# The last stage of a decoder kernel: chains of layers over two, three and three tiles in place of four and four

### What is the reference?

```python
x = x + retention_stack(layernorm(x), ...)                    # L3_attn: 4 layers in a row
x = x + deformable(ctx_1024, ctx_1024, layernorm(x), ...)     # L3_xattn: sampled lines
x = x + hashed_experts(layernorm(x), ...)                     # L3_ffn: 8 experts, chosen by a hash

# one retention layer, 8 heads of 16; Dm is a causal decay over the positions
h = layer_norm(X); Q, K, V = rotate(h @ Wq), rotate(h @ Wk), h @ Wv
Y = group_norm(((Q @ K.T) * Dm) @ V)
X = X + (silu(h @ Wg) * Y) @ Wo
X = X + gelu(layer_norm(X) @ W1) @ W2

# deformable attention: for each row, 16 heads and 5 samples, a position made from the row itself
q = x @ Wq + bq; pos = own_position + q @ Woff.T + boff       # wrapped and scaled
k_s, v_s = the table's rows at floor(pos) and floor(pos) + 1, mixed by the fraction
out = (softmax(q . k_s) . v_s) @ Wo + bo
```

### What was edited?

The chains become three, over two, three and three tiles. The samples of tiles 0 and 1 are used between chain 1 and chain 2, those of tiles 2 and 3 after chain 2. All operations of a chain take the width of that chain; steps on tiles that a chain does not have are left out (a chain of two tiles has no second pair of scores and no second `norm`, a chain of three has no fourth product). GpSimd waits for an `index` ahead of tiles 0, 2 and 5. The count of `between` products in a layer is as before, and they run in all layers of chain 0 and in layers 2 and 3 of chains 1 and 2. The experts stay in two halves of four tiles. Cut to its core:

```diff
+WIDTHS = [2, 3, 3]
+STARTS = [0, 2, 5]
...
-    out = [("chain", c) for c in range(CHUNKS_OF_T)] + [("post", t) for t in range(CHUNK)]
+    out = [("chain", 0), ("chain", 1), ("post", 0), ("post", 1), ("chain", 2), ("post", 2), ("post", 3)]
     for half in range(CHUNKS_OF_T):
         out.append(("prepare", half))
...
         def slot(c, j):
-            return (CHUNK * c + j) % (CHUNK + 1)
+            return (STARTS[c] + j) % (CHUNK + 1)
...
             for t in range(NT):
-                if t % CHUNK == 0:
-                    pool.wait_ge(vector_done, by_dve("index", t // CHUNK))
+                if t in STARTS:
+                    pool.wait_ge(vector_done, by_dve("index", STARTS.index(t)))
                 if t >= 4:
                     pool.wait_ge(vector_done, by_dve("used", t - 4))
...
                     pe.wait_ge(vector_done, by_dve("prod1", c, i))
-                    scores(1)
+                    if width > 2:
+                        scores(1)
                     weigh(1)
...
                     between(c, i, 4, bank=0)
-                    pe.wait_ge(vector_done, by_dve("y3", c, i))
-                    norm(1)
+                    if width > 2:
+                        pe.wait_ge(vector_done, by_dve(f"y{width - 1}", c, i))
+                        pe.wait_ge(scalar_done, by_act("dev2a", c, i))
+                        norm(1)
...
             def retention(c, i):
-                mine = [X[:, j, :] for j in range(CHUNK)]
+                width = WIDTHS[c]
+                wide = width * P
+                mine = [X[:, j, :] for j in range(width)]
...
-                nc.vector.tensor_scalar(hTc[:], k.ps[:, 4, 0:W], ln[:, 0:1], ln[:, 1:2], ALU.mult, ALU.add).then_inc(vector_done, 1)
+                nc.vector.tensor_scalar(hTc[:, 0:wide], k.ps[:, 4, 0:wide], ln[:, 0:1], ln[:, 1:2], ALU.mult, ALU.add).then_inc(vector_done, 1)
...
-                product(2)
-                product(3)
+                if width > 2:
+                    dve.wait_ge(tensor_done, by_pe("scores1", c, i))
+                    for j in range(2, width):
+                        product(j)
                 gathered_heads(1)
-                gathered_heads(2)
+                if width > 2:
+                    gathered_heads(2)
                 dve.wait_ge(scalar_done, by_act("silu", c, i))
                 scaled(0)
-                gathered_heads(3)
-                scaled(1)
+                if width > 3:
+                    gathered_heads(3)
+                if width > 2:
+                    scaled(1)
```

More of the change, by code:

```diff
@@ L3281, in last_tallies @@
             for i in range(LAYERS):
+                absent = {2: ("prod2", "prod3", "y2", "y3", "yT1", "dev2b", "scores1", "pv2", "pv3", "norm1"),
+                          3: ("prod3", "y3", "pv3"), 4: ()}[WIDTHS[n]]
                 for e in ("var1", "h1", "hT1", "rotq", "rotk", "rin", "qv", "qin", "state", "prod0", "prod1", "y0", "prod2", "prod3",
                           "y1", "y2", "yT0", "y3", "yT1", "var3", "h2", "hT2"):
-                    by_dve.add(e, n, i)
+                    if e not in absent:
+                        by_dve.add(e, n, i)
                 for e in ("dev1", "even", "odd", "silu", "kq", "dev2a", "dev2b", "dev3", "hid"):
-                    by_act.add(e, n, i)
+                    if e not in absent:
+                        by_act.add(e, n, i)
                 for e in ("hT1", "proj", "v", "g", "turns", "kv", "scores0", "carried", "pv0", "scores1", "pv1", "pv2", "norm0", "pv3",
                           "norm1", "wo", "hT2", "up", "down"):
-                    by_pe.add(e, n, i)
+                    if e not in absent:
+                        by_pe.add(e, n, i)
             for e in ("var4", "h3", "hT3", "qpT", "index"):
@@ L3477, in _, with turn_tiles @@
         def _(pe):
-            def turn_tiles(bank, src):
-                for j in range(CHUNK):
+            def turn_tiles(bank, src, width=CHUNK):
+                for j in range(width):
                     last = nc.tensor.transpose(k.ps[:, bank, j * P:(j + 1) * P], src[:, j, :], k.ident[:])
@@ L3496, in chain @@
                     pe.wait_ge(vector_done, by_dve("h1", c, i))
-                    turn_tiles(4, hb).then_inc(tensor_done, 1)
+                    turn_tiles(4, hb, width).then_inc(tensor_done, 1)
                     between(c, i, 2)
                     pe.wait_ge(vector_done, by_dve("hT1", c, i))
-                    for j in range(CHUNK):
+                    for j in range(width):
                         last = nc.tensor.matmul(k.ps[:, j // 2, 2 * P * (j % 2):2 * P * (j % 2 + 1)], hTc[:, j * P:(j + 1) * P],
@@ L3507, in chain @@
                     last.then_inc(tensor_done, 1)
-                    nc.tensor.matmul(k.ps[:, 3, :], raw[:, i, 3, :], hTc[:], start=True, stop=True).then_inc(tensor_done, 1)
+                    nc.tensor.matmul(k.ps[:, 3, 0:wide], raw[:, i, 3, :], hTc[:, 0:wide], start=True, stop=True).then_inc(tensor_done, 1)
                     between(c, i, 2)
@@ L3521, in scores @@
                     def scores(two):
-                        for j in (2 * two, 2 * two + 1):
+                        for j in range(2 * two, min(2 * two + 2, width)):
                             for g in range(4):
@@ L3536, in norm @@
                     def norm(two):
-                        nc.tensor.matmul(k.ps[:, 5, 2 * P * two:2 * P * (two + 1)], blocks[:, 0:P], sq[:, 2 * P * two:2 * P * (two + 1)],
+                        half = slice(2 * P * two, min(2 * P * (two + 1), wide))
+                        nc.tensor.matmul(k.ps[:, 5, half], blocks[:, 0:P], sq[:, half],
                                          start=True, stop=True).then_inc(tensor_done, 1)
@@ L3552, in chain @@
                     pe.wait_ge(vector_done, by_dve("prod1", c, i))
-                    scores(1)
+                    if width > 2:
+                        scores(1)
                     weigh(1)
[L3555 to L3558, removed]
+                    if width > 2:
+                        pe.wait_ge(vector_done, by_dve("y0", c, i))
+                        pe.wait_ge(vector_done, by_dve("prod2", c, i))
+                        weigh(2)
+                    if width > 3:
+                        pe.wait_ge(vector_done, by_dve("prod3", c, i))
                     pe.wait_ge(vector_done, by_dve("y1", c, i))
                     norm(0)
-                    weigh(3)
+                    if width > 3:
+                        weigh(3)
                     between(c, i, 4, bank=0)
-                    pe.wait_ge(vector_done, by_dve("y3", c, i))
-                    norm(1)
+                    if width > 2:
+                        pe.wait_ge(vector_done, by_dve(f"y{width - 1}", c, i))
+                        pe.wait_ge(scalar_done, by_act("dev2a", c, i))
+                        norm(1)
                     between(c, i, 3, bank=0)
-                    for j in range(CHUNK):
+                    for j in range(width):
                         if j % 2 == 0:
@@ L3572, in chain @@
                     pe.wait_ge(vector_done, by_dve("h2", c, i))
-                    turn_tiles(3, hb).then_inc(tensor_done, 1)
+                    turn_tiles(3, hb, width).then_inc(tensor_done, 1)
                     between(c, i, 2)
@@ L3576, in chain @@
                     for m in range(2):
-                        last = nc.tensor.matmul(k.ps[:, m, :], w1[:, i, m * P:(m + 1) * P], hTc[:], start=True, stop=True)
+                        last = nc.tensor.matmul(k.ps[:, m, 0:wide], w1[:, i, m * P:(m + 1) * P], hTc[:, 0:wide], start=True, stop=True)
                     last.then_inc(tensor_done, 1)
@@ L3586, in chain @@
                 pe.wait_ge(vector_done, by_dve("h3", c))
-                turn_tiles(3, hb).then_inc(tensor_done, 1)
+                turn_tiles(3, hb, width).then_inc(tensor_done, 1)
                 pe.wait_ge(vector_done, by_dve("hT3", c))
-                nc.tensor.matmul(k.ps[:, 4, 0:W], k.wT[n + "Wq"][:], hTc[:], start=True, stop=True).then_inc(tensor_done, 1)
-                for j in range(CHUNK):
+                nc.tensor.matmul(k.ps[:, 4, 0:wide], k.wT[n + "Wq"][:], hTc[:, 0:wide], start=True, stop=True).then_inc(tensor_done, 1)
+                for j in range(width):
                     last = nc.tensor.matmul(k.ps[:, 1, j * P:(j + 1) * P], hTc[:, j * P:(j + 1) * P], k.wT[n + "Wq"][:], start=True, stop=True)
@@ L3654, in root @@
                 act.wait_ge(vector_done, at)
-                nc.scalar.activation(dst[:], src[:], ACT.Sqrt).then_inc(scalar_done, 1)
+                nc.scalar.activation(dst, src, ACT.Sqrt).then_inc(scalar_done, 1)
             def chain(c):
-                root(dev, var, by_dve("var", c))
+                width = WIDTHS[c]
+                wide = width * P
+                root(dev[:, 0:width], var[:, 0:width], by_dve("var", c))
                 for i in range(LAYERS):
-                    root(dev, var, by_dve("var1", c, i))
```

(139 more changed lines are left out.)

### What does the profiler show before the change?

How to read it: one execution, slowest core, us unless ns; L and a number is a source line. 1 busy time by engine, 2 the same in 40 slices (tenths; PEclk the granted TensorE clock), 3 DMA queues, 4 the chain that set the end, 5 groups by cost and what they waited for, 6 DMA issues and landing times. The chain is left out here.

```text
span 5487.9 us, 98350 instructions
## 1 busy us (share of the span) xinstructions
PE 4087.6 (74%) x37515; PEld 1540.9 (28%) x37515; DVE 3530.4 (64%) x9620; ACT 2637.4 (48%) x3507; POOL 774.5 (14%) x990
## 2 busy tenths in 40 slices
PE   4956899954799999999864999999978675601214
PEld 2333344432222222222342222222225443300002
DVE  5544666667898888898246888888843566631213
ACT  2522566642266666666513888888871021100001
POOL 0000000002000000000003000000000004777772
PEclk9967999977699999999976999999989887855557
DMA  0031000052311112011005111211110500000000
GB/s 14 1 83 22 12 12 12 5 201 85 121 22 34 31 32 82 22 34 29 8 4 169 31 42 42 45 43 41 41 17 22 159 0 9 14 13 13 13 13 8
DMA packets 141953, 219.45 MB, mean 40 GB/s; under 512 B 52533, under 2 KB 106900, under 8 KB 139354
## 3 DMA queue, kind: packets, MB, share of 16 engines
q1 hardware_dynamic: 96994, 184.66, 12.2%
q0 software_dynamic: 20480, 10.53, 1.3%
q10 hardware_dynamic: 24008, 17.98, 1.1%
HBM read 160.78 MB, written 52.28 MB: 39 GB/s over the span
## 5 line engine op out<-in xcount | busy, mean ns | idle before, releaser
L1770 ACT ACTIVATE probs<-ps 128x1024 f32<-128x1024 f32 x1632 | 1593.0, 1024 | 442.5 <-PE ps L1710 437.4
L1825 DVE CUSTOM_DVE_ANT_0 junk<-ps,mask 128x512 bf16<-128x512 f32 (+1 forms) x1664 | 1039.2, 669 | 125.6 <-PE ps L1664 87.5
L1726 PE MATMUL ps<-probs,vstack 128*18 128x512 f32 x6528 | 875.9, 600 | 0.0
L1664 PE MATMUL ps<-kturned,qturned 49*64 49x512 bf16 (+3 forms) x5178 | 790.7, 391 | 57.1 <-DVE maxima L1825 21.7
L1825 DVE CUSTOM_DVE_ANT_0 junk<-ps,nothing 128x512 bf16<-128x512 f32 (+1 forms) x1080 | 670.0, 657 | 130.5 <-PE ps L1664 130.4
L3473 POOL DMA_INDIRECT line<-table,index x640 | 619.7, 968 | 661.6 <-DVE index L3846 466.9
L1710 PE MATMUL ps<-qturned,kturned 53*64 53x512 bf16 x6528 | 625.2, 394 | 21.0 <-ACT probs L1770 13.6
L1664 PEld LDWEIGHTS ps<-kturned,qturned 49*64 49x64 bf16 (+1 forms) x5178 | 216.7, 103 | 876.1 <-issue 411.2
L3600 PE MATMUL ps<-ident,attended 128*128 128x128 f32 x8 | 3.8, 474 | 512.3 <-DVE attended L3870 512.3
L1695 PE MATMUL ps<-maskT,split 64*128 64x512 bf16 x1632 | 321.3, 384 | 2.6 <-DVE maxima L1825 2.5
L1710 PEld LDWEIGHTS ps<-qturned,kturned 53*64 53x64 bf16 x6528 | 186.4, 104 | 413.8 <-issue 253.7
(11 more groups left out here) (735 smaller groups left out, 5276.5 us busy)
## 6 DMA issues: line engine op xcount, KB each, us to landing
vstack<-values_heads SPq DMA_DIRECT2D x128, 229.5 KB, 4.6
mask_raw<-in_mask_BxSxS_if SPq DMA_DIRECT2D x8, 3202.0 KB, 18.2
kturned<-keys_parts SPq DMA_DIRECT2D x384, 54.0 KB
kturned<-keys_parts SPq DMA_DIRECT2D x384, 48.0 KB
table<-lines SPq DMA_DIRECT2D x51, 256.0 KB
line<-table,index POOLq DMA_INDIRECT x640, 2.3
keys_parts<-parts SPq DMA_DIRECT2D x24, 384.0 KB, 2.7
kapart<-keys_apart SPq DMA_DIRECT2D x160, 48.0 KB
```

Source lines behind the costliest of these rows:

```text
L1664: last = nc.tensor.matmul(ring(e)[part, 0:hi - lo], qturned[rows, h % 3, m * P + part.start:m * P + part.stop], src, start=True, stop=True ...
L1726: last = nc.tensor.matmul(k.ps[at:at + PAIR, 4, :], vstack[:, h % 2, first, t, :], probs[:, (h * KT + t) % slots, first, :], start=(t < 2) ...
L1770: nc.scalar.activation(probs[:, u % slots].rearrange("p b n -> p (b n)"), k.ps[:, bank:bank + 2, :].rearrange("p b n -> p (b n)"), ACT.Exp ...
L1825: nc.vector.tensor_tensor_reduce(junk[:, bank_of[e], 0:hi - lo], ring(e)[:, 0:hi - lo], lost, 1.0, -3.0e38, ALU.subtract, ALU.max, maxima[ ...
```

### How fast was the old version?

| what | us |
|---|---|
| median of three runs | 5491.76 (5488.08 to 5493.57) |
| profiled execution, its own time | 5489.93 |
| profiled execution, its span | 5487.9 |
| TensorE busy | 4087.6 (74%) |
| VectorE busy | 3530.4 (64%) |
| ScalarE busy | 2637.4 (48%) |
| GpSimd busy | 774.5 (14%) |

### What happened to the run time?

The kernel now needs 1.6% less time.

| | before | changed |
|---|---|---|
| median, us | 5489.92 (5484.11 to 5493.57, 4 runs) | 5397.26 (5393.64 to 5407.66, 4 runs) |
| ratio to before | | 0.9835 (95% interval 0.9818 to 0.9853) |
| profiled execution, its span, us | 5487.9 | 5392.1 |
| first of the last stage's layers starts at | 4342.2 | 4343.5 |
| first gather at | 4579.6 | 4484.6 |

The changed kernel is faster by 92.7 us on the medians and by 95.8 us between the two profiled executions. The lower half of the table places those 95.8: the stage starts 1.3 us later, chain 0 ends 96.3 us sooner after that start, the gathers run 1.6 us shorter from first to last, and the tail is 0.8 us longer. In effect all of it is chain 0, the first chain of layers.

What follows compares the result with a forecast made beforehand. The gathers, which start once chain 0 has written its index, were taken to bound the stage. About 94 us off chain 0 less 3 us for a gap gave 91 off 5491.8, about 5401 us, between 5386 and 5422.

Steps and rivals of the forecast that it cites:

- the gathers set the end: Last stage: 640 gathers run without a gap from chain 0's index to 5393 us; some 95 us after them stays untouched.
- The size of chain 0: First chain of layers, 237 us before: about 94 us off, so gathers start from about 4486 us.
- VectorE's work: In each layer of chain 0: 36 us busy, nearly all halved with two tiles, about 17 us off.
- waits: On TensorE and ScalarE in each layer of chain 0: shrink by perhaps 4 us.
- the chain's ends: Head and tail of chain 0, outside its layers: another 10 us off.
- The gap ahead of the third tile: Two tiles feed gathers for 204 us, chain 1 takes about 195, just enough; 3 us allowed for a gap.
- The last chain: Chain 2 and two posts: some 225 us, fitting into the next 305 us of gathers.
- The rival: Gathers throughout: fuller overlap with layers slows each from 1.26 to some 1.45 us, 120 us more, about 5520; slower given 0.02.

### Why was the prediction right?

The main cause: the stage ends behind 640 gathers that GpSimd issues one after the other, 812 us in all, and they can start as soon as the first chain of layers (chain 0) has written its index. With two tiles that chain takes 140.8 us in place of 237.1, so the first gather starts at 4484.6 us in place of 4579.6, and the end moves with it: 5489.92 us became 5397.26.

- That the gathers set the end, without a gap and with a fixed tail of some 95 us behind the last of them, held: from first to last start they took 813.5 us before and 811.9 after, and the tail 94.8 and 95.6. A kernel with the same three chains but three tiles in the first had that chain 39.3 us longer and took 36.9 us more than the changed kernel.
- The size of chain 0 was nearly right: forecast were about 94 us off, from about 17 us of VectorE's work and 4 us of waits in each of four layers and 10 us at the chain's ends. Measured were 96.3. From one layer to the next it took 50.9 to 53.0 us before and 30.3 to 31.8 after, some 21 us less, as forecast. Of these the work gave 16 us (35.3 to 19.2) and the waits 5, so two small misses cancelled, and the chain's ends gave 12.6 us in place of 10 (96.3 less four times 20.9). The work is not quite halved with the tiles: VectorE was busy for 88.8, 125.1 and 160.0 us in a first chain of two, three and four, which is some 36 us for each further tile on top of some 17 us that stay (an estimate from these three).
- The gap ahead of the third tile: 3 us were allowed, and there was none. This term was mis-sized. Chain 1 was put at 195 us, halfway between chains of two and four tiles, and took 187, while the gathers of the first two tiles lasted 201.5: some 15 us to spare. Halfway was wrong because the waits do not grow evenly: VectorE was idle for 52 us in a first chain of two tiles, 55 in one of three and 77 in one of four, and for 55, 61 and 82 us in later chains of two, three and four. In the first chains the trace shows where: the wait for ScalarE's part of the group norm is 5.5 us with two tiles, none with three, and 6.2 with four; from three tiles to four the wait for the query and key products rises from 7.4 to 13.4 us, and that for the last product of the feed-forward part from 16.6 to 22.8. Why TensorE delivers these products so much later for a fourth tile stays open. That the condition itself is real was shown by widening chain 1 to four tiles: 40.0 us of idle time ahead of the third tile, and 37.0 us on the total.
- The last chain fits: forecast were 225 us for it and for two posts (the steps that use the samples of one tile); from chain 1's end to chain 2's they took 216 us, while the gathers of the three tiles that GpSimd had in hand lasted 306.
- The rival, that the fuller overlap would slow the gathers from 1.26 to some 1.45 us each, did not come: 811.9 us over 639 spacings is 1.271 us, against 1.273 before.
- Using the first two tiles' samples ahead of the third chain was given no price in the forecast, and rightly: with all samples used behind the third chain the kernel took 5398.23 us. What that order does is to free line buffers that GpSimd does not yet ask for.
- That 91 us were forecast and 92.7 measured on the medians is closer than the terms are. By the two profiles 95.8 us were gained, with chain 0 some 2 us and the gap 3 us better than forecast, and the four runs of the changed kernel alone lie 14 us apart.

### What carries over to other kernels?

Where one serial resource sets the end, a change to the work ahead of it is worth what it takes off the way to that resource's first instruction, as long as the resource is kept fed; look for the smallest first piece of work that lets it start, and make the first piece small even if the total of the work grows (here the chains took 515.5 us in all in place of 481.5). Then check each later piece against one condition: it must be done before the pieces in hand run out. To size a narrower chain, scale the busy time with the width after taking off the part that does not depend on it, but read the waits from a trace of that width, since they do not scale.

### What did the runs show of the hardware?

The gathers keep their pace of one in 1.25 us beside layers, apart from single ones, but lose it for a moment beside a `post`, the step that uses the samples of a tile. GpSimd's timeline of the changed kernel (start, us, instruction, idle before it and what ended it), around the first large products of tile 1's samples:

```profile
4686.14 0.94 POOL L3480 DMA_INDIRECT line<-table,index  x1 [0.30 <-issue]
4687.39 2.16 POOL L3480 DMA_INDIRECT line<-table,index  x1 [0.30 <-issue]
4689.85 1.23 POOL L3480 DMA_INDIRECT line<-table,index  x1 [0.30 <-issue]
4691.38 1.22 POOL L3480 DMA_INDIRECT line<-table,index  x1 [0.30 <-issue]
4692.90 0.94 POOL L3480 DMA_INDIRECT line<-table,index  x1 [0.30 <-issue]
```

And VectorE's:

```profile
4687.24 1.49 DVE L3880 TENSOR_TENSOR prod<-line,frac 128x1280 f32<-128x1280 f32 x1 [2.44 <-DMA line<-table,index]
4688.76 1.49 DVE L3881 TENSOR_TENSOR prod<-line,frac 128x1280 f32<-128x1280 f32 x1
4690.29 1.49 DVE L3883 TENSOR_TENSOR prod<-prod 128x1280 f32<-128x1280 f32 x1
```

While VectorE works on three operations of two SBUF inputs each, three gathers take 5.5 us from start to start (4687.39 to 4692.90) where three otherwise take 3.75 (1.25 each): 1.8 us lost, and 0.7 and 1.2 us at two other posts of this run. The rows show how: each of the three gathers starts inside one of these operations and ends 0.82 us after that operation's end (4689.55 after 4688.73, 4691.08 after 4690.25, 4692.60 after 4691.78), as if it could not go on before. The same holds over the whole run: 37 of its 640 gathers took more than 1.0 us, and all of them but the very first ended within 0.03 us of 0.82 us after the end of a VectorE operation. Against 0.94 us each they lost some 13 us together, 10 of them beside these three operations. Two gathers that started well inside one of these operations took 0.94 us all the same, and why is open.

The Trainium skill, in "SBUF — State Buffer", section "SBUF: two separate sides", tells of a port pair that VectorE and GpSimd share as an exclusive lock, held for a whole instruction by whichever starts first; a VectorE operation with two SBUF inputs takes part in it only against a GpSimd operation that reads SBUF, as a gather does with `index`. The ends 0.82 us behind VectorE's agree with such a lock, apart from the two gathers that were not slowed; whether it is the cause was not tried. The loss is 1.8 us beside 4.5 us of such operations, since a gather loses at most what is left of the operation that it meets (1.34, 0.40 and 0.40 us after the three starts).

The last stage's own start also moved between runs that are alike up to there, from 4334.9 us in one profile to 4349.9 in another, so the stages of two profiles are better compared from that start than by the span.
